# Expand: variances of four tiles in one bank, hidden rows split 128 + 64, and a stored x + attended that contract reads

## What was changed

- Variances: the four averaging matmuls of a step have 32 output columns each and write partitions 0-31, 32-63, 64-95 and 96-127 of one PSUM bank. One Ln and one Exp on 128 x 512 take the place of four each.
- Four new matmuls in a step (`share`) spread each tile's 1/std from a block of 32 partitions to 96 rows in PSUM, with a constant that has a one in the first row of each block.
- The centring is folded into the hidden weights (`w1c = centre x w1n`), so the normed tile is `(tin + shift0) * spread`, and `pc` serves the variance alone, with two banks in place of four.
- Hidden rows: 128 + 64 in place of 96 + 96. The 64-row parts of two tiles fill the two halves of one bank's partitions, so a step has six Gelu operations in place of eight.
- GpSimd forms `ut = x + tin`, and expand stores it (tensor `u` in DRAM). Contract loads `u` in place of x and attended, ScalarE adds the shift in place, and GpSimd has no work there.

```diff
+                if 0 <= t < CH:
+                    after(sp, joined, 1, t, 1)
+                    sp.dma_start(u4[:, :, t * HB:(t + 1) * HB], ut[:, m, :].rearrange("c (b n) -> c b n", b=B)).then_inc(u_out[m], 16)
...
+                        sp.dma_start(hidden[0:MA, k, :, r * RUN:(r + RW) * RUN],
+                                     hida[:, o].rearrange("c s r b w -> c s (r b w)")).then_inc(stored[o], 16)
+                        for h in range(2):
+                            sp.dma_start(hidden[MA:MLP, k, :, (r + RT * h) * RUN:(r + RT * h + RT) * RUN],
+                                         hidb[h * MB:(h + 1) * MB, o].rearrange("c s r b w -> c s (r b w)")).then_inc(stored[o], 16)
...
+        @block.gpsimd
+                nc.gpsimd.tensor_tensor(ut[:, m], xin[:, m], tin[:, m], ALU.add).then_inc(joined, 1)
...
+            def hidden_a(t, o, s):
+                k = s + s // 2
+                after(pe, normed, NT, t, s + 1)
+                after(pe, h_act, NH, t, max(k - 1, 0))
+                nc.tensor.matmul(ph[:, k % 2, :], w1c[:, 0:MA], yt[:, o, s * T:(s + 1) * T], start=True, stop=True).then_inc(h_mm, 1)
+            def hidden_b(t, o, b):
+                k = 3 * b + 2
+                after(pe, h_act, NH, t, k - 1)
+                for h in range(2):
+                    s = 2 * b + h
+                    mm = nc.tensor.matmul(ph[h * MB:(h + 1) * MB, k % 2, :], w1c[:, MA:MLP], yt[:, o, s * T:(s + 1) * T],
+                                          start=True, stop=True)
+                mm.then_inc(h_mm, 1)
+            def centre(t, n, s):
+                after(pe, summed, NT, t, s + 1)
+                after(pe, squared, NT, t, s - 1)
+                nc.tensor.matmul(pc[:, s % 2, :], e.centre[:], tin[:, n, s * T:(s + 1) * T], start=True, stop=True).then_inc(centred, 1)
+            def share(t, p):
+                if p == 0:
+                    after(pe, inverted, 1, t, 1)
+                after(pe, normed, NT, t, 2 * p)
+                for s in (2 * p, 2 * p + 1):
+                    mm = nc.tensor.matmul(pr[:, s % 2, :], sel[s * Q:(s + 1) * Q, :], rstd[s * Q:(s + 1) * Q, :], start=True, stop=True)
+                mm.then_inc(spread, 1)
             def step(t, m, has):
                 if has(t):
+                    after(pe, squared, NT, t, NT)
+                    after(pe, logged, 1, t)
                     for s in range(NT):
-                        nc.tensor.matmul(pv[:, s % 2, :], e.mean[:], sq[:, s, :], start=True, stop=True).then_inc(varied, 1)
+                        mm = nc.tensor.matmul(pv[s * Q:(s + 1) * Q, :], e.mean[:, 0:Q], sq[:, s, :], start=True, stop=True)
+                    mm.then_inc(varied, 1)
+                for b in range(B):
...     in this order: hidden_a(t-1, 2b), centre(t+1, 2b), hidden_a(t-1, 2b+1), centre(t+1, 2b+1), share(t, b), hidden_b(t-1, b)
...
-                        nc.scalar.activation(rstd[:, s, :], pv[:, s % 2, :], ACT.Ln, bias=e.eps[0:C, :]).then_inc(logged, 1)
-                        nc.scalar.activation(rstd[:, s, :], rstd[:, s, :], ACT.Exp, scale=-0.5).then_inc(inverted, 1)
+                    nc.scalar.activation(rstd[:], pv[:], ACT.Ln, bias=e.eps[:]).then_inc(logged, 1)
+                    nc.scalar.activation(rstd[:], rstd[:], ACT.Exp, scale=-0.5).then_inc(inverted, 1)
...
-                            in0=pc[:, s, :].rearrange("c (q s) -> c q s", s=PH), scalar=bc[:, s // 2:s // 2 + 1],
-                            in1=rstd[:, s, :].rearrange("c (q s) -> c q s", s=PH), op0=ALU.add, op1=ALU.mult).then_inc(normed, 1)
+                            in0=tin[:, m, s * T:(s + 1) * T].rearrange("c (q s) -> c q s", s=PH), scalar=e.shift0[:, s // 2:s // 2 + 1],
+                            in1=pr[:, s % 2, :].rearrange("c (q s) -> c q s", s=PH), op0=ALU.add, op1=ALU.mult).then_inc(normed, 1)
...     contract:
-                        sp.dma_start(xin[:, m, :, here], x4[:, :, there]).then_inc(loaded[m], 16)
-                        sp.dma_start(ain[:, m, :, here], a4[:, :, there]).then_inc(loaded[m], 16)
+                        sp.dma_start(uin[:, m, :, here], u4[:, :, there]).then_inc(loaded[m], 16)
...
-                    nc.scalar.activation(res[:, m, b], xin[:, m, b], ACT.Identity, bias=shift[:, b:b + 1],
-                                         scale=gain[:, b:b + 1]).then_inc(scaled, 1)
+                    nc.scalar.activation(uin[:, m, b], uin[:, m, b], ACT.Identity, bias=shift[:, b:b + 1]).then_inc(shifted, 1)
...
-                nc.gpsimd.tensor_tensor(res[:, m], res[:, m], ain[:, m], ALU.add).then_inc(joined, 1)
```

More of the change, by code:

```diff
@@ L69, in constants @@
     batch = (part[:, None] // (P // B) == np.arange(B)[None]).astype(np.float32)
+    sel = np.zeros((P, C), np.float32)
+    sel[::32] = 1.0
     channel, feature = np.arange(P), np.arange(HD)
@@ L74, in constants @@
     first = np.broadcast_to(np.arange(NC1, 0, -1, dtype=np.float32), (P, 64, NC1)).copy()
-    return dict(c_pairs=pairs, c_fold=fold, c_batch=batch, c_same=same, c_headc=headc, c_first=first, c_ident=ident, c_groups=groups, c_centre=centre, c_mean=mean)
+    return dict(c_sel=sel, c_pairs=pairs, c_fold=fold, c_batch=batch, c_same=same, c_headc=headc, c_first=first, c_ident=ident, c_groups=groups, c_centre=centre, c_mean=mean)
 class Env:
@@ L883, in stage_expand @@
     CH = H // RW
-    G = MLP // C
+    MA = P
+    MB = MLP - MA
     RT = T // W
+    Q = P // NT
+    NH = NT + B
     with ExitStack() as ctx:
@@ L891, in sem @@
             return ctx.enter_context(nc.semaphore(f"ex_{name}"))
-        xin, ain, tin = (sb(n, [C, U, N]) for n in ("xin", "ain", "tin"))
+        xin, ain, tin, ut = (sb(n, [C, U, N]) for n in ("xin", "ain", "tin", "ut"))
         yt = sb("yt", [C, U, N])
-        sq, rstd = sb("sq", [C, NT, T]), sb("rstd", [C, NT, T])
-        hid = sb("hid", [C, U, G, PH, RW, B, PW])
+        sq, rstd = sb("sq", [C, NT, T]), sb("rstd", [P, T])
+        hida = sb("hida", [MA, U, PH, RW, B, PW])
+        hidb = sb("hidb", [P, U, PH, RT, B, PW])
         w1 = sb("w1", [C, MLP])
-        w1n = sb("w1n", [C, MLP])
-        vecs = sb("vecs", [C, 4])
-        bias = sb("bias", [C, G])
+        w1n, w1c = sb("w1n", [C, MLP]), sb("w1c", [C, MLP])
+        sel = sb("sel", [P, C])
+        vecs = sb("vecs", [C, 2])
+        fb = sb("fb", [P, 2])
+        bias = sb("bias", [P, 2])
         bc = sb("bc", [C, B])
-        pc = ctx.enter_context(nc.psum_tensor("ex_pc", [C, NT, T], F32))
-        pv = ctx.enter_context(nc.psum_tensor("ex_pv", [C, 2, T], F32))
-        ph = ctx.enter_context(nc.psum_tensor("ex_ph", [C, 2, T], F32))
+        pc = ctx.enter_context(nc.psum_tensor("ex_pc", [C, 2, T], F32))
+        pv = ctx.enter_context(nc.psum_tensor("ex_pv", [P, T], F32))
+        pr = ctx.enter_context(nc.psum_tensor("ex_pr", [C, 2, T], F32))
+        ph = ctx.enter_context(nc.psum_tensor("ex_ph", [P, 2, T], F32))
         w_in, prep, prep_mm = sem("w_in"), sem("prep"), sem("prep_mm")
@@ L907, in stage_expand @@
         stored = [sem(f"stored{m}") for m in range(U)]
-        summed, centred, squared, varied, logged, inverted, normed, h_mm, h_act = (
-            sem(n) for n in ("summed", "centred", "squared", "varied", "logged", "inverted", "normed", "h_mm", "h_act"))
+        u_out = [sem(f"u_out{m}") for m in range(U)]
+        summed, joined, centred, squared, varied, logged, inverted, spread, normed, h_mm, h_act = (
+            sem(n) for n in ("summed", "joined", "centred", "squared", "varied", "logged", "inverted", "spread", "normed", "h_mm", "h_act"))
         a = e.aps
-        x4 = e.x.rearrange("b c n -> c b n")
-        a4 = e.attn.rearrange("b c n -> c b n")
-        hid6 = e.hid.rearrange("(g c) k s r n -> g c k s (r n)", g=G)
+        x4, a4, u4 = (v.rearrange("b c n -> c b n") for v in (e.x, e.attn, e.u))
+        hidden = e.hid.rearrange("c k s r n -> c k s (r n)")
+        RUN = B * PW
         block = ctx.enter_context(nc.Block())
@@ L919, in places, with issued @@
             return [(k, r)] * (k < NS) + [(k - 1, r + SR)] * (r + SR < RS and k > 0)
-        NST = sum(G * len(places(t)) for t in range(CH))
+        def issued(m, t):
+            return 16 * sum(3 * len(places(q)) for q in range(m, t, U))
         @block.sync
@@ L925, in _ @@
             for d, s in ((w1[:], a["L0_conv_fc1_w"]), (vecs[:, 0:1], column(a["L0_conv_norm2_w"])),
-                         (vecs[:, 1:2], column(a["L0_conv_norm2_b"])), (vecs[:, 2:3], column(a["L0_conv_fc1_b"][0:C])),
-                         (vecs[:, 3:4], column(a["L0_conv_fc1_b"][C:MLP]))):
+                         (vecs[:, 1:2], column(a["L0_conv_norm2_b"])), (fb[:, 0:1], column(a["L0_conv_fc1_b"][0:MA])),
+                         (fb[0:MB, 1:2], column(a["L0_conv_fc1_b"][MA:MLP])), (fb[MB:P, 1:2], column(a["L0_conv_fc1_b"][MA:MLP])),
+                         (sel[:], a["c_sel"])):
                 sp.dma_start(d, s).then_inc(w_in, 16)
@@ L933, in _ @@
                     after(sp, summed, NT, t + 1)
```

(150 more changed lines are left out.)

## What the kernel has to compute

```
x2 = attended + _gn(x)                       # 96 channels per pixel
y = _layernorm(tok2, norm2_w, norm2_b)       # over the 96 channels, tok2 = x2 as tokens
y = _gelu(y @ fc1_w + fc1_b)                 # expand: 96 -> 192
dw = depthwise 5x5 convolution of y          # conv
y = y + _gelu(dw + dw_b)
tok2 = y @ fc2_w + fc2_b + tok2              # contract: 192 -> 96, with the residual
x = x + tok2                                 # layer 0's own residual
```

## Where the time went without the edit

| what | us |
|---|---|
| median of 3 runs | 9520.23 |
| lowest and highest | 9518.53, 9526.84 |
| the profiled execution's own time | 9547.47 |
| its span in the trace | 9545.9 |
| expand, 4351 to 5476 us of the span | 1125 |
| convolution, 5476 to 6340 | 864 |
| contract, 6340 to 7285 | 945 |

### Profiler output for the unedited kernel

One profiled execution on the slowest core, in us unless ns is written; L12 is line 12 of the kernel. 1 busy time (PEld: TensorE's weight loads), 2 busy tenths in 40 slices (PEclk: granted clock), 3 DMA queues, 4 the chain that ended last, 5 costly groups with the idle time before them and its releaser, 6 DMA issues. The chain is left out here.

```text
span 9545.9 us, 166288 instructions
## 1 busy us (share of the span) xinstructions
PE 8184.8 (86%) x46897; PEld 4117.1 (43%) x46897; DVE 6041.2 (63%) x11948; ACT 5463.1 (57%) x8674; POOL 2031.3 (21%) x2821
## 2 busy tenths in 40 slices
PE   2979999999999999996888799976666999979998
PEld 0325555555555555542222255532222555545554
DVE  6347777777777777773444366643334777757776
ACT  2976777777777777776999822221112444434444
POOL 0003444444444444431000022223331000000000
PEclk9989999999999999998999999987777999989999
DMA  7663333343333334325777699999995211112220
GB/s 268 198 181 95 120 116 106 110 122 109 105 118 119 106 108 124 110 73 155 200 200 200 176 297 307 309 273 271 266 274 157 53 30 49 40 40 53 53 53 27
DMA packets 1102803, 1376.83 MB, mean 144 GB/s; under 512 B 120978, under 2 KB 892114, under 8 KB 1083922
## 3 DMA queue, kind: packets, MB, share of 16 engines
q1 hardware_dynamic: 835536, 1149.79, 41.8%
q0 software_dynamic: 30672, 110.12, 4.4%
q10 hardware_dynamic: 236530, 116.22, 4.1%
HBM read 655.91 MB, written 432.93 MB: 114 GB/s over the span
## 5 line engine op out<-in xcount | busy, mean ns | idle before, releaser
L656 DVE TENSOR_REDUCE at_mx<-at_psS 128x2 f32<-128x512 f32 x2888 | 1890.8, 685 | 110.0 <-PE at_psS L481 38.6
L579 ACT ACTIVATE at_pr<-at_psT 128x1024 f32<-128x1024 f32 x1444 | 1438.9, 1024 | 470.8 <-PE at_psT L491 470.7
L481 PE MATMUL at_psS<-at_ks,at_qs 96*128 96x256 bf16 x5776 | 1001.6, 275 | 46.9 <-DVE at_mx L656 3.2
L491 PE MATMUL at_psT<-at_qs,at_ks 98*128 98x256 bf16 x5776 | 874.7, 273 | 44.3 <-DMA at_qs<-at_nmt 43.6
L1261 PE MATMUL ct_ps<-ct_zin,ct_w 96*96 96x512 f32 x1024 | 624.5, 778 | 321.6 <-DVE ct_out L1300 285.4
L1137 PE MATMUL cv_ps<-cv_hin,cv_band 128*128 128x390 f32 x2304 | 777.5, 496 | 82.5 <-POOL cv_band L1125 73.0
L503 PE MATMUL at_psO<-at_pr,at_vs 128*32 128x256 f32 x11552 | 773.6, 385 | 2.1 <-ACT at_pr L579 2.1
L1175 DVE TENSOR_TENSOR cv_z<-cv_d,cv_hin 64x1152 f32<-64x1152 f32 x384 | 545.4, 1420 | 303.6 <-ACT cv_d L1154 297.7
L481 PEld LDWEIGHTS at_psS<-at_ks,at_qs 96*128 96x128 bf16 x5776 | 481.8, 98 | 550.8 <-DVE at_mx L656 428.0
L491 PEld LDWEIGHTS at_psT<-at_qs,at_ks 98*128 98x128 bf16 x5776 | 529.2, 97 | 266.9 <-issue 205.5
L1571 ACT ACTIVATE cl_fsq<-cl_ps_p 128x512 f32<-128x512 f32 x512 | 305.7, 597 | 544.5 <-PE cl_ps_p L1448 544.5
(11 more groups left out here) (205 smaller groups left out, 14615.3 us busy)
## 6 DMA issues: line engine op xcount, KB each, us to landing
at_qs<-at_parts SPq DMA_DIRECT2D x2166, 64.0 KB, 2.5
at_ks<-at_parts SPq DMA_DIRECT2D x2166, 64.0 KB, 2.5
hidden<-ex_hid SPq DMA_DIRECT2D x144, 792.0 KB, 7.3
cv_hin<-hidden SPq DMA_DIRECT2D x192, 594.0 KB, 5.4
hidden_sum<-cv_z ACTq DMA_DIRECT2D x192, 576.0 KB, 6.0
ct_zin<-hidden_sum SPq DMA_DIRECT2D x126, 768.0 KB, 17.5
at_ys<-y_normed POOLq DMA_DIRECT2D x152, 384.0 KB, 5.3
stats_xin<-x SPq DMA_DIRECT2D x24, 2048.0 KB, 7.2
```

The lines of the kernel that those rows point to most:

```text
L481: mm = nc.tensor.matmul(psS[:, u % 2, (h % 2) * TOK:(h % 2 + 1) * TOK], qs[0:KQ, m, h, b * TOK + nt * P:b * TOK + nt * P + P], ks[0:KQ, m, ...
L491: mm = nc.tensor.matmul(psT[:, u % 2, h % 2, kt * TOK:(kt + 1) * TOK], ks[0:KM, m, h, b * TOK + kt * P:b * TOK + kt * P + P], qs[0:KM, m, ...
L579: nc.scalar.activation(pr[:, u].rearrange("p h k n -> p h (k n)"), psT[:, u % 2, :, :], ACT.Exp).then_inc(t_exp, 1)
L656: nc.vector.tensor_reduce(mx[:, 2 * hp:2 * hp + 2, b * 2 + nt], psS[:, u % 2, :].rearrange("p (h k) -> p h k", h=2), AX.X, ALU.max).then_i ...
```

## Forecast, written ahead of the run

Contract was taken as bound by transfers, expand by nearly full PE and ACT, ending bound by DMA. Gains of 165 and 125 us, 290 off 9520, gave 9230 us, range 9165 to 9320.

## On the chip

Run time went down by 3.5%.

The changed kernel takes 9179.8 us (median of four runs, 9164.7 to 9194.5) against 9519.4 of the kernel before: a ratio of 0.9645, 95% interval 0.9623 to 0.9668, or about 340 us less.

The account below looks back on a forecast made before the run.

Parts of the forecast that it names:

- The sum of the forecast: Whole kernel: 165 us from contract plus 125 us from expand, 290 us off 9520.
- Contract is bound by transfers, and the bytes set its gain: Contract: DMA share 1.02 at 265 GB/s; losing one of five 0.79 MB transfers a step gains 185 us, taken as 165.
- That deduction: Contract: gain lowered from 185 to 165 us, because the 0.73 clock makes matmuls long and the two buffers leave a loop.
- GpSimd's add in contract costs nothing: Contract: GpSimd's 4.5 us a step are not on the path.
- ScalarE's share of expand: Expand: ACT drops three Ln, three Exp and two Gelu, 5.3 us of a step, from 15.5 to 10.2.
- Matmuls in different column blocks run together: Expand on PE: four averages cost about one matmul, four 64-row products two; a step takes 15 at most, or 12.9 us.
- The strongest way to slower: Expand: small matmuls do not overlap, PE needs 17.2 us a step, expand goes to 1300 us, kernel about 9540; slower 0.03.
- Expand ends bound by the rate of its transfers: Expand: 269 MB at 281 GB/s take 956 us, about 1000 with start, end and shorter store runs; gain 125 us.
- the ceiling of the forecast: Expand's transfers: 281 GB/s when full, from 194 GB/s at a share of 0.69.

## Review

### Why the prediction was right in time and direction, and where its reasons were not

The forecast was 9230 us with a range of 9165 to 9320, and the kernel took 9179.8. Two causes were forecast to sum: contract loses one of five transfers in a step, and expand loses work of ScalarE and of TensorE's waits. With x + attended alone the kernel took 198 us less, with the restructured expand alone 128 us less; together they took 340 less. So the main cause is contract's missing 50 MB, and the second is expand's packed variances. The sum of the forecast was 290 us: contract was taken 35 to 50 us too small, expand was met.

- **Contract is bound by transfers, and the bytes set its gain: right, and taken too small.** The stage showed a DMA share of 1.02 before and after, and went from 959 to 736 us. With one load put back that nothing reads it took 948 us, and the whole kernel 215 us more. Over the runs the stage took 922 to 959 us with five transfers (three kernels) and 736 to 759 with four (five kernels): about 943 and 743 on average, a ratio of 0.79 where the bytes give 0.80. The forecast worked out 185 us from the bytes and then took 165, because of a slow clock and a loop over two buffers. That deduction was the mistake. TensorE's clock rose from 0.73 to 0.82, its busy time fell from 625 to 558 us, and VectorE's waits for its own stores fell by as much as the stage, from 563 to 340 us.
- **GpSimd's add in contract costs nothing: right.** It took 4.5 us in every step, and the stage without it but with five transfers took 948 us.
- **ScalarE's share of expand: right.** Forecast to fall from 15.5 to 10.2 us a step; measured 675.65/64 = 10.6. Nearly all of expand's gain comes from the packed variances, that is the one Ln and Exp for four tiles with the spreading and the folded centring: with them, and the hidden rows kept at 96 + 96, expand took 1021 us, with 128 + 64 it took 1008, and before it was 1136. In the kernel before, TensorE waited 83.7 us for `ex_rstd` ahead of the averages; in the changed one that wait is gone. The parts of the packed variances were not run apart.
- **Matmuls in different column blocks run together: right.** Four 32-column averages took 1.00 us where one full matmul takes 0.86, and pairs of 64-column products 1.01. The two spreading products of 32 input rows also ran as a pair, in 1.03; the forecast had allowed two full ones. A full matmul beside a packed group takes 0.95 or 0.96, which the forecast left out. At full clock TensorE's work is 4 x 0.86 + 4 x 0.955 + 1.00 + 2 x 1.01 + 2 x 1.03 = 12.3 us a step, where the forecast had 12.9. It was busy for 890/64 = 13.9, since part of the work ran at half the clock. In the Trainium skill, "TensorE: Matmul & The Clock Gate", section "Part 3: Packing small matmuls — row/col tiling", matmuls that leave part of the array idle run concurrently when each has its own row or column tile; this trace agrees, with 3.4 times the rate for four (4 x 0.86 against 1.00). A packed group takes 0.14 to 0.17 us more than one matmul, and a full matmul beside it 0.1 more. In the Trainium skill, "TensorEngine Tiling (Array Packing)", section "Key Properties", a change of the tiling mode drains the engine; these extra times would fit that, but no run separated it.
- **The strongest way to slower, that the small matmuls do not overlap, did not happen:** four of them took 1.00 us and not 3.4. Its price was also added up loosely: expand at 1300 in place of 1125 us and contract's 165 us give 9530 us, where the forecast said about 9540.
- **Expand ends bound by the rate of its transfers: wrong, though its gain of 125 us was met (127 in the traces, 128 alone).** This is the step that failed, and the size came out right by chance. The forecast took 281 GB/s as the most that could be had, by dividing 194 GB/s by a share of 0.69. Without the 50 MB of x + attended, at 223 GB/s and a share of 0.79, expand still took 988 us, and with the add done but not stored 999. What bounds it is the order in SyncE's program: the loads of step t+2 stand behind the stores of the hidden rows of t-2, which wait for the last Gelu of that step. SyncE stood at these stores for 515 us of expand. The loads come in about 10 us after their issue, TensorE waited 82 us for them in all, and behind one wait of 6.4 us its matmuls ran at half the clock. With these stores moved one step back in the program and nothing else changed, TensorE's waits for the loads fell to 5 us, expand took 872 us and the kernel 9041. The stage then moved the same tensors at 314 GB/s, more than the ceiling of the forecast.

So the change made room in the engines that it could use only in part: from expand's 1136 us it took 127, and 136 more lay behind the place of the hidden rows' stores in a queue.

What stays open is a spread of contract between kernels with the same contract code and the same bytes, 922 and 959 us, and 736 and 746 (and 759 where it read attended in place of the stored sum). It was not traced to a cause; it is why the missing transfer is put at 200 to 215 us and not at the 223 that two traces alone give.

### What to carry to other kernels

In a stage whose transfers show a share of 1.0, try first to take away bytes: contract's time followed them nearly in proportion (0.79 of the time for 0.80 of the bytes), and the add beside them was free. When a change relieves the engines of a pipelined stage, look next at which transfer the queue issues behind which wait; here the loads behind stores that wait for a step's last Gelu cost TensorE 1 us of waits while a step took 17.6 us, and 82 us once it took 15.6. A ceiling worked out as rate over busy share is not a measured ceiling: test it by taking the bytes away.

### What the runs showed of the hardware that was not expected

- The same mix of transfers in expand ran at 272 GB/s with a share of 0.90 and at 314 GB/s with a share of 1.00, so the rate grew by more than the share (272/0.90 = 302). Contract's mix at a share of 1.02 gave 265 to 277 GB/s. Rate over share was 281 to 283 in the three expands that do not store x + attended, and 299 to 314 in those that do. A busy share does not convert into one rate.
- Stalls of TensorE cost more than themselves: behind a wait of 6.37 us TensorE's matmuls stood 1.7 us apart in place of 0.86, at a granted clock of 0.50, and with the waits gone expand fell by 136 us where 77 us of waits had gone. TensorE's busy time for the same matmuls fell from 890 to 819 us, as its mean clock rose from 0.90 to 0.97.
